# A graph network kernel: the first convolution's bias rows on their own semaphore, and a store cut into 112 and 13 rows

**Profile.** How to read it: one execution, slowest core, us unless ns; L and a number is a source line. 1 busy time by engine, 2 the same in 40 slices (tenths; PEclk the granted TensorE clock), 3 DMA queues, 4 the chain that set the end, 5 groups by cost and what they waited for, 6 DMA issues and landing times. The chain is left out here.

```text
span 1901.9 us, 21787 instructions
## 1 busy us (share of the span) xinstructions
PE 1730.4 (91%) x8779; PEld 1188.2 (62%) x8779; DVE 910.9 (48%) x1968; ACT 471.9 (25%) x819; POOL 268.1 (14%) x190
## 2 busy tenths in 40 slices
PE   6999997899999999998889689858999999998897
PEld 4766675544644645786866477647786556645784
DVE  6765477542646645564253425364741112367411
ACT  0221014041041041222264226422211111111320
POOL 0000002101001000232242124311210000212130
PEclk9999998999999999998999799968998989989899
DMA  4577656420301200422000200002204010102100
GB/s 165 217 274 278 254 222 253 151 84 2 137 1 34 78 0 1 159 69 98 8 2 1 89 1 1 1 1 67 94 1 138 0 56 0 51 0 94 54 36 27
DMA packets 43739, 152.21 MB, mean 80 GB/s; under 512 B 5720, under 2 KB 9104, under 8 KB 38530
## 3 DMA queue, kind: packets, MB, share of 16 engines
q1 hardware_dynamic: 42190, 149.22, 21.8%
q10 hardware_dynamic: 1448, 1.59, 0.2%
HBM read 140.30 MB, written 10.50 MB: 79 GB/s over the span
## 5 line engine op out<-in xcount | busy, mean ns | idle before, releaser
L434 PE MATMUL PS<-hot_src,hot_dst 125*125 125x447 bf16 (+4 forms) x1600 | 223.8, 299 | 18.8 <-DVE hot_src L265 18.8
L434 PEld LDWEIGHTS PS<-hot_src,hot_dst 125*125 125x125 bf16 x1600 | 184.2, 137 | 72.9 <-DVE hot_src L265 19.6
L61 PE MATMUL PS<-part_w_high,part_x_high 128*128 128x512 f32 (+1 forms) x392 | 149.3, 381 | 4.3 <-DVE all_X L1227 2.3
L61 PE MATMUL PS<-part_w_low,part_x_high 128*128 128x512 f32 (+1 forms) x392 | 147.6, 376 | 0.0
L61 PE MATMUL PS<-part_w_high,part_x_low 128*128 128x512 f32 (+1 forms) x392 | 146.7, 374 | 0.0
L1308 POOL TENSOR_TENSOR part_w_low<-all_W,part_w_high 128x2048 fp32r<-128x2048 f32 x19 | 89.9, 4732 | 356.6 <-ACT part_w_high L1303 356.6
L1029 PE MATMUL PS<-all_CT,art_weights_and_weighted 125*128 125x313 f32 x480 | 129.6, 432 | 1.1 <-ACT art_weights_and_weighted L975 1.1
L61 PE MATMUL PS<-all_W,part_h_columns 128*125 128x512 f32 x240 | 106.7, 600 | 11.3 <-DMA all_V<-in_L_gnn_cb 8.4
L1029 PEld LDWEIGHTS PS<-all_CT,art_weights_and_weighted 125*128 125x128 f32 x480 | 92.1, 192 | 38.5 <-issue 2.6
L819 POOL TENSOR_SCALAR part_messages<-all_XN 125x512 f32<-125x512 f32 x15 | 28.7, 1919 | 561.0 <-POOLq L2770 319.2
L61 PE MATMUL PS<-all_W,part_hidden_columns 128*125 128x512 f32 x240 | 105.0, 592 | 0.0
(11 more groups left out here) (386 smaller groups left out, 2883.3 us busy)
## 6 DMA issues: line engine op xcount, KB each, us to landing
all_W<-in_basis SPq DMA_DIRECT2D x32, 2048.0 KB, 8.4
all_W<-in_L_gnn_mw SPq DMA_DIRECT2D x6, 2048.0 KB, 12.2
all_W<-in_L_ffn_W_exp SPq DMA_DIRECT2D x8, 1024.0 KB, 5.4
all_W<-in_L_ffn_experts SPq DMA_DIRECT2D x8, 1024.0 KB, 5.4
all_W<-in_lora_fc SPq DMA_DIRECT2D x8, 1024.0 KB, 10.1
mixed_dram<-all_W SPq DMA_DIRECT2D x2, 2048.0 KB, 15.8
all_W<-mixed_dram SPq DMA_DIRECT2D x2, 2048.0 KB, 9.6
relations_dram<-all_V SPq DMA_DIRECT2D x2, 1691.9 KB
```

The lines of the kernel that those rows point to most:

```text
L61: last = pe.matmul(out, lhsT, rhs, start=(n == 0), stop=(n == len(pairs) - 1))
L434: return pe.matmul(PS[0:P, bank, at:at + end - first], hot_dst[:, slot, m * P:(m + 1) * P], hot_src[:, slot, first:end], start=(c == first ...
```

**Starting point.**

- median of 3 runs: 1902.15 us (1898.41 to 1904.29)
- the profiled execution's own time: 1903.63 us
- its span: 1901.9 us
- granted TensorE clock, mean: 0.945
- TensorE busy: 1730.4 us (91%)
- VectorE busy: 910.9 us (48%)
- ScalarE busy: 471.9 us (25%)
- GpSimd busy: 268.1 us (14%)
- TensorE idle ahead of the products with w1 (line 61), all layers: 11.3 us, 8.4 us of it ended by the DMA that loads in_L_gnn_cb
- store of the relation counts (line 873): 2 DMAs of 1691.9 KB each

**Task.**

```python
def _genconv(x, src, dst, t, w1, b1, lg, lb, w2, b2):
    m = jax.nn.relu(x[src]) + EPS
    z = m * t
    zmax = segment_max(z, dst)                 # finite or 0
    e = jnp.exp(z - zmax[dst])
    denom = segment_sum(e, dst)
    alpha = e / (denom[dst] + 1e-16)
    agg = segment_sum(alpha * m, dst)
    h = agg + x
    h = jax.nn.relu(_ln(h @ w1 + b1, lg, lb))  # 512 -> 1024
    return h @ w2 + b2                         # 1024 -> 512

x1 = _genconv(x, src, dst, *p['c0'])
x2 = x1 + relu(_ln(_genconv(x1, src, dst, *p['c1']), ...))
x3 = x2 + relu(_ln(_genconv(x2, src, dst, *p['c2']), ...))
out = concatenate([x1, x2, x3], axis=1) @ cw + cb
```

**Modification.** The three bias rows of the first convolution count on a semaphore `rows_in` instead of `loaded[0]`, whose expected count falls from 6 loads to 3. VectorE waits for `rows_in` behind its wait for `loaded[0]`, in the first layer alone; TensorE and ScalarE don't wait for it. Each of the two stores of relation counts is issued as two DMAs, of rows 0 to 111 and rows 112 to 124. The load that the counting block calls goes by the common function `load_part(0, sp)`, which leads to the same three transfers.

```diff
--- before.py
+++ after.py
@@ -870,9 +870,11 @@
                 else:
                     sp.wait_ge(S["first_counts"], len(PIECES))
                     for n, c in enumerate((b.first_counts, b.second_counts)):
-                        sp.dma_start(b.relations_dram[n], c).then_inc(b.relations_stored, 16)
-                    sp.wait_ge(b.relations_stored, 32)
-                    load_conv_rows(sp, b, t, L.slot, L.loaded, L.layer)
+                        for rows in (slice(0, 112), slice(112, P)):
+                            sp.dma_start(b.relations_dram[n, rows], c[rows]).then_inc(b.relations_stored, 16)
+                    sp.wait_ge(b.relations_stored, 64)
+
+                    load_conv_rows(sp, b, t, L.slot, S["rows_in"], L.layer)
                     sp.wait_ge(b.total_stored, 16)
                     sp.wait_ge(b.mixed_stored, 16)
                 L.load_next(sp)
@@ -919,6 +921,8 @@
                     dve.scalar_tensor_tensor(hT[:, c, half(h)], hT[:, c, half(h)], L.keep, b.XT[:, c, half(h)],
                                              ALU.mult, ALU.add).then_inc(A["h"], 1)
                 dve.wait_ge(L.loaded, L.loads)
+                if layer == 0:
+                    dve.wait_ge(S["rows_in"], 16 * 3)
                 for m in range(TILES):
                     dve.wait_ge(*L.at("up", m + 1))
                     bank = 2 * (m % 2)
@@ -2734,7 +2738,7 @@
 
 def build(nc, t, out):
     b = Buffers(nc)
-    loaders = ([lambda sp, s, d, n=n: load_conv(sp, b, t, s, d, n) for n in range(3)] +
+    loaders = ([lambda sp, s, d, n=n: load_conv(sp, b, t, s, d, n, with_rows=n > 0) for n in range(3)] +
                [lambda sp, s, d: load_experts(sp, b, t, s, d, "L0_ffn_W_exp", "L0_ffn_gate", "L0_ffn_gate_bias",
                                               "L0_ffn_b_exp")] +
                [lambda sp, s, d, n=n: load_attention(sp, b, t, s, d, n) for n in range(2)] +
@@ -2744,7 +2748,7 @@
                 lambda sp, s, d: load_isomorphism(sp, b, t, s, d),
                 lambda sp, s, d: load_lora(sp, b, t, s, d)])
 
-    LOADS = [6, 7, 7, 7, 9, 9, 5, 4, 4, 4, 4, 7]
+    LOADS = [3, 7, 7, 7, 9, 9, 5, 4, 4, 4, 4, 7]
     numbers = iter(range(1 + len(loaders)))
     loaded = [nc.alloc_semaphore(f"loaded_{n}") for n in range(len(loaders))]
     b.counts_loaded = nc.alloc_semaphore("counts_loaded")
@@ -2771,7 +2775,7 @@
             b.part = f"part{next(numbers)}"
             part(nc, b, t, *args)
 
-    run(count_edges, lambda sp: load_conv(sp, b, t, 0, loaded[0], 0, with_rows=False))
+    run(count_edges, lambda sp: load_part(0, sp))
     run(convs, [own(n) for n in range(3)], gate_of(3, 9))
     with nc.sbuf_tensor("log_counts", [P, TILES, PADDED], F32) as C, nc.sbuf_tensor("edged", [P, TILES], F32) as edged:
         run(ffn_threshold, *own(3), C, edged)
```

**Forecast.** The prediction took TensorE, busy for 91% of the span, to set the end. Gap 6.9 us plus clock 1.9 us made 8.8 us: 1902.15 - 8.8 = 1893.3 us; predicted 1893.5 us, range 1890 to 1897.

**After the run.** The kernel needs nearly the same time, 0.48% less.

The kernel after takes 1892.59 us (median of 6 runs, 1891.2 to 1893.15), the kernel before 1900.95 us (median of 6, the three from ahead of the prediction and three taken with it). The ratio is 0.9952, with a 95% interval of 0.9941 to 0.9963: 0.48% faster, which would be 9.1 us, with 7.0 to 11.2 us by the interval; the medians differ by 8.4 us.

A forecast was written before the change was run, and what follows sets the result against it.

The forecast's parts named there:

- Step 1: Before the first layer's first w1 product: TensorE waits only for VectorE's column sum, not the bias rows; 6.9 us saved.
- Step 2: First w1 product after the gap: a shorter gap keeps the clock up, 6.8 us instead of 8.7, saving 1.9 us.
- Step 3: Bias rows at VectorE: even with the old store they land about when needed, 377.7 us; split store adds nothing.
- Step 4: Store of relation counts: 112 rows over all 16 engines shrink 32 us to some 10 to 15 us.
- Step 5: Everything behind the first convolution hangs on TensorE and loads it triggers, so the 8.8 us should reach the end.
- The rival: Later dense stretch: TensorE gets its low clock some 30 us more, costing 15 us, about 1908 us; chance of slower 0.02.

**Why the prediction was right.**

**The main cause.** In the kernel before, TensorE sat idle for 8.36 us between the first convolution's last sum and its first product with w1, since it waited for bias rows which only VectorE needs, and which were held back by a slow store to DRAM. The kernel after has a gap of 1.49 us there, and the product behind it runs at the full clock. Either part of the change alone, the own semaphore or the faster store, closes the gap. From last sum to VectorE's second bias addition 23.84 us became 15.49, 8.35 us less, and the kernel became 8.4 us faster (1900.95 to 1892.59 us).

**Step 1, the gap: right.** It was forecast that TensorE would start when its own input is ready, 6.9 us sooner. Measured: 8.36 - 1.49 = 6.87 us.

**Step 2, the clock: right in kind, and its size not settled.** It was forecast that the first product, 8.7 us at a granted clock of 0.55, would take 6.8 us at the full clock: 1.9 us less. In the trace it took 7.24 us, so 1.44 us less. The sum subtracted two different things: 8.7 us ran from the start of a product to VectorE's addition behind it, and 6.8 us from one addition to the next. From the start of the first product to the addition it is 7.21 to 7.24 us in the four traces at the full clock, 0.4 us more than 6.8. That the clock was the cause, and not the DMA traffic beside it, was shown by filling the gap with products that nobody reads: granted clock 1.00, first product 7.24 us, kernel 0.19% faster (0.10 to 0.29%, or 1.9 to 5.5 us), although the load was awaited as long as before. That interval lies above the 1.44 us of the one trace before; in the trace of the kernel with its store cut at 115 and 10 rows, which is as fast as the kernel before, the first product lost 2.81 us. So what the low clock costs on average is not settled, and 1.9 us may be too little. The Trainium skill, "TensorE: Matmul & The Clock Gate", section "What's actually happening", says that an idle array falls to 1.2 GHz and comes back to 2.4 GHz after sustained work; this case's traces agree, with clocks of 0.50 to 0.55 behind gaps of 8.36 and 6.12 us and of 1.00 behind one of 1.49 us.

**Step 3, the two parts do not add: right.** It was forecast that with the old store the rows would land about when VectorE needs them, so that the faster store only insures the gain. With the semaphore alone the kernel took 1892.69 us (ratio 0.9962, 0.9948 to 0.9976) and the stretch 15.50 us; the rows landed an estimated 0.4 to 0.9 us before they were needed. With the split store alone it took 1891.03 us (ratio 0.9955, 0.9939 to 0.9972) and the stretch was again 15.50 us. What the forecast did not say outright is that the store alone would have been enough as well, and with more to spare: it issues the rows 16 us before TensorE's last sum.

**Step 4, the size of the store: just over what was named.** 10 to 15 us had been named for 112 rows over all 16 engines; it took 16.0 us, against 32.5 us before. With 7 rows of the large part and one of the small on an engine, against 25 rows on each of 5 engines before, an estimate is 32.5 x 8 / 25 = 10.4 us. The DMA share was 0.95 from 338 to 348 us, 0.49 from 348 to 350 and 0.05 from 350 to 352, so some engines ended late. The store was not alone on its engines: the two relations are 2 x 1691.9 KB, 3.47 MB, while 3.98 MB went over SyncE's queue from its issue to that of the bias rows (3.93 MB in the kernel before), and just ahead of it some 5 engines were still busy with the 125-row store of the total counts (share 0.30). SyncE also took 6.71 us to issue its four DMAs. Which of the two made it longer than the estimate was not tested. It cost nothing. The width itself was tested: cut at 115 and 10 rows instead of 112 and 13, with as many DMAs, the store took 31.3 us at a share of 0.32 and the kernel 1901.01 us, as before (ratio 1.0003). The Trainium skill, "DMA: Bandwidth & Descriptors", section "Why a DMA increments its semaphore by 16 and not by 1", states that a DMA runs on the largest number of engines up to 16 that divides the size of the slowest dimension on both of its sides. By that, 125 and 115 rows go to 5 engines and 112 to 16. The shares agree: 0.32 for 125 and for 115 rows, 0.95 for 112 rows.

**Step 5, everything behind moves up: right.** It was forecast that the local gain reaches the end, since TensorE stays the bottleneck. Local 8.35 us and measured 8.4 us agree, and that they do so within 0.1 us is luck: the interval of the runs is 7.0 to 11.2 us, and in the trace with 115 rows, a kernel as fast as the one before, the same stretch took 390.85 - 367.88 = 22.97 us instead of 23.84. The closeness of the forecast, 8.8 us, says no more than that it lies in that interval. The second layer's weights are issued 18.8 us earlier than before (353.23 against 372.00 us), and this brings nothing: with the semaphore alone they are issued at 373.38 us and the kernel's time is the same within its interval.

**The rival** for a slower end was that less rest would cost TensorE its full clock in some later dense stretch, some 30 us of it. Nothing of the kind is seen: the mean granted clock rose from 0.945 to 0.950, and behind the second addition 1508.7 us (1901.9 - 393.24) became 1507.3 us (1890.5 - 383.23).

**What to carry to other kernels.**

Give each consumer a wait for what it reads, and no more: loads that share a semaphore make every engine wait for the slowest, here the bias rows, held back by a store of other data. When a store holds a buffer that a load needs, look at the share of busy DMA engines during it: 0.32 with a row count of 125 meant 5 of 16, and a cut at 112 rows, a multiple of 16, halved the store, while a cut at 115 changed next to nothing (31.3 us for 32.5). And when two cures act on the same gap, expect the gain once; to know whether both are needed, run each alone.

**What was not expected of the hardware.**

A shorter idle gap did not cost less behind it. With the store cut at 115 and 10 rows and the shared semaphore, TensorE waited 6.12 us and its first product then took 10.05 us (granted clock 0.50 from 373 to 377 us, 0.55 from 377 to 380); in the kernel before it waited 8.36 us and the product took 8.68 us. The clock stayed at 1.2 GHz for 5.7 us of the first product in the one and for 2.9 us in the other. Behind a gap of 1.49 us the product took 7.21 to 7.24 us in three traces, with both parts of the change and with either alone, as it did behind a gap of 0.16 us. So in the two traces a gap of 6 to 8 us cost its own length and 1.4 to 2.8 us more.

SyncE spent 6.71 us on issuing the four DMAs of 112 and 13 rows (6.23 us in the run with the store alone), 2.05 us on the four of 115 and 10 rows, and 0.88 us on the two of 125 rows. It had nothing else to do meanwhile. Both cut stores are four DMAs, so their number does not make the difference; whether the number of engines does was not tested.
